# Last tiles transposed in PSUM banks of their own, first expert choice spread over the last slots, combine weights on ScalarE, and a 256-row slot last

**Profiler page.** How to read it: one execution, slowest core, us unless ns; L and a number is a source line. 1 busy time by engine, 2 the same in 40 slices (tenths; PEclk the granted TensorE clock), 3 DMA queues, 4 the chain that set the end, 5 groups by cost and what they waited for, 6 DMA issues and landing times.

```text
span 748.4 us, 19660 instructions
## 1 busy us (share of the span) xinstructions
PE 632.9 (85%) x6956; PEld 509.6 (68%) x6956; DVE 521.7 (70%) x1404; ACT 382.3 (51%) x995; POOL 410.1 (55%) x437
## 2 busy tenths in 40 slices
PE   2934789989998873159999999999999999999991
PEld 1412456656666562038898989989898998989891
DVE  9963998998899877955566665656666565666651
ACT  2753778878788863244444444434434443443430
POOL 6053699998999990023344455354535535454333
PEclk9975655565556655569999999999999999999996
DMA  9824888997898961193696968779696877959552
GB/s 293 291 67 126 230 278 276 311 283 226 284 315 280 283 213 49 21 378 121 204 343 188 277 196 284 260 236 333 182 292 199 288 237 245 329 165 314 188 118 22
DMA packets 83587, 172.60 MB, mean 231 GB/s; under 512 B 14305, under 2 KB 47970, under 8 KB 83490
## 3 DMA queue, kind: packets, MB, share of 16 engines
q1 hardware_dynamic: 61570, 133.42, 53.8%
q0 software_dynamic: 13216, 17.87, 12.6%
q10 hardware_dynamic: 8704, 20.06, 7.0%
HBM read 133.69 MB, written 38.14 MB: 230 GB/s over the span
## 4 chain that ended last, share of the span: by engine, by line
PE 55%; POOL 21%; DVE 9%; issue 7%; DMA 3%; ACT 3%; SPq 1%; POOLq 0%; DVEq 0%; ACTq 0%
PE bank L1118 47%; POOL whl L516 8%; POOL x L749 3%; POOL vp L597 2%; POOL x L752 2%; PE bank L1112 2%; POOL qE L613 2%; POOL kw L605 2%; DMA out<-res,TS 2%; DVE rowjb L237 1%; PE bank L1161 1%; PE bank L330 1%; DVE R L994 1%; DMA EB<-e_d 1%; ACT qT L313 1%
## 5 line engine op out<-in xcount | busy, mean ns | idle before, releaser
L1118 PE MATMUL bank<-xh,w 128*128 128x256 bf16 (+2 forms) x2024 | 255.5, 246 | 1.1 <-DVE xl L1186 1.1
L1118 PE MATMUL bank<-xl,w 128*128 128x256 bf16 (+2 forms) x1012 | 217.0, 246 | 0.0
L1100 POOL DMA_INDIRECT out<-res,TS x73 | 115.3, 1579 | 147.7 <-DMA out<-res,TS 83.2
L1214 ACT ACTIVATE sg<-bank 128x256 f32<-128x256 f32 (+2 forms) x236 | 83.4, 353 | 209.2 <-PE bank L1118 209.2
L1118 PEld LDWEIGHTS bank<-xh,w 128*128 128x128 bf16 x2024 | 168.4, 98 | 15.6 <-issue 1.3
L1093 POOL DMA_INDIRECT xg<-y_d,TG x73 | 71.6, 981 | 123.6 <-DVE cwt L1181 61.8
L1264 DVE TENSOR_TENSOR hf<-sg,bank 128x256 f32<-128x256 f32 (+1 forms) x180 | 69.9, 388 | 82.7 <-ACT sg L1214 81.7
L1118 PE MATMUL bank<-w,hh 128*128 128x256 bf16 x756 | 122.9, 273 | 0.0
L516 POOL TENSOR_TENSOR whl<-wst,whl 128x408 bf16<-128x408 f32 x96 | 96.3, 1027 | 38.7 <-ACT whl L501 38.7
L1118 PEld LDWEIGHTS bank<-xl,w 128*128 128x128 bf16 x1012 | 97.5, 98 | 6.9
L1118 PE MATMUL bank<-w,hlo 128*128 128x256 bf16 x315 | 85.9, 273 | 0.0
(11 more groups left out here) (218 smaller groups left out, 1105.3 us busy)
## 6 DMA issues: line engine op xcount, KB each, us to landing
w<-w_d SPq DMA_DIRECT2D x37, 1408.0 KB
w<-w_d SPq DMA_DIRECT2D x37, 768.0 KB, 7.5
wst<-in_wts SPq DMA_DIRECT2D x32, 612.0 KB, 5.9
w_d<-whl ACTq DMA_DIRECT2D x32, 612.0 KB, 7.2
vb<-in_kv SPq DMA_DIRECT2D x8, 528.0 KB, 5.1
xa<-in_x SPq DMA_DIRECT2D x8, 512.0 KB, 7.9
kT<-in_kv SPq DMA_DIRECT2D x8, 512.0 KB, 8.8
xc<-in_x SPq DMA_DIRECT2D x8, 512.0 KB, 8.1
```

The source lines that it names most:

```text
L1100: nc.gpsimd.indirect_dma_start(out, bass.IndirectOffsetOnAxis(ap=TS[a:z, c:c + 1], axis=0), res[s % 3][a:z, j, :], None, bounds_check=TOK ...
L1118: mm = nc.tensor.matmul(dst, l, r, start=(n == 0), stop=(n == len(pairs) - 1))
L1214: nc.scalar.activation(sg[n % 2][0:K, 0:W], bank[0:K, 2 + n % 4, 0:W], ACT.Silu).then_inc(f_sg, 1)
```

**Old kernel.**

- time, median of 3 runs: 750.1 us (749.66 to 751.5)
- profiled execution: 750.19 us, span in the trace 748.4 us
- mean granted TensorE clock: 0.821
- PE / DVE / ACT / POOL busy: 85% / 70% / 51% / 55% of the span

**Reference program.**

```python
x = x + tanh(g_xattn) * xattn(layernorm(x), ctx, ctx, ...)   # 8 heads, causal, gated
y = layernorm(x)
scores = sigmoid(y @ gate.T + bias)                          # 4096 x 9
top, selected = top_k(scores, 2)
top = top / (sum(top) + 1e-20)
cw = einsum('tk,tke->te', top, one_hot(selected, 9))
for e in range(9):                                           # hidden width 704
    h = silu(y @ w1[e].T) * (y @ w3[e].T)
    out = out + cw[:, e:e+1] * (h @ w2[e].T)
return x + tanh(g_ffn) * out
```

**Patch.** Four things are changed. The last four tiles are transposed into banks 4 to 7, and their logits go to bank 0, each bank behind a wait for its last reader; in the last slots the transpose stands ahead of the logits of the tile before. The choice for tiles 0 to 23 is cut into pieces (`r_sigmoid_dve`, `r_max_dve`, `r_first_dve`, `r_mark_dve`) that VectorE runs between the last slots. The combine weights are made by 64 activations on ScalarE, kept apart for first and second choice (a row of `y_d` has 18 of them behind the 256 features, where it had 9 and padding to 16), and `Mb` is made before the normalisation. In the tables `TG`, which the gathers read, is made before `TS`, and the two products and reductions of `pk` become one of each. Last, the final round of sets runs 512, 128, 64, 256 in place of 512, 256, 128, 64, and the two halves of the last slot have banks, waits and scatters of their own.

```diff
 NAHEAD = 3
-YW = D + 16
+YW = D + 2 * NE
...
     nc.scalar.activation(rs[:, r, lo:hi], lv[:, r, lo:hi], ACT.Exp, scale=-0.5).then_inc(c_rs, 1)
+def turned_y(t):
+    return bank[:, 3 if t < NT - NC else 4 + t % NC, 0:KD * P]
+def logits(b, c=0, n=NC):
+    first = (LG0 if b < NB - 1 else 0) + c * NE
+    return bank[:, 3 if b < NB - 1 else 0, first:first + n * NE]
...
     ge(act, c_lp, t - 1)
-    nc.scalar.copy(yT[t % 2][:, :, :].rearrange("p k t -> p (k t)"), bank[:, 3, 0:KD * P]).then_inc(c_yc, 1)
+    nc.scalar.copy(yT[t % 2][:, :, :].rearrange("p k t -> p (k t)"), turned_y(t)).then_inc(c_yc, 1)
...
     ge(act, c_lp, NC * (b + 1))
-    nc.scalar.copy(lg[:, b * NC:(b + 1) * NC, :].rearrange("p c e -> p (c e)"),
-                   bank[:, 3, LG0:LG0 + NC * NE]).then_inc(c_lg, 1)
+    nc.scalar.copy(lg[:, b * NC:(b + 1) * NC, :].rearrange("p c e -> p (c e)"), logits(b)).then_inc(c_lg, 1)
...
     ge(pe, c_y, t + 1)
-    ge(pe, c_yc, t)
+    if t < NT - NC:
+        ge(pe, c_yc, t)
+    else:
+        ge(pe, b_C, 2 * NT)
+        ge(pe, b_st, 3 * NB)
     for k in range(KD):
-        mm = nc.tensor.transpose(bank[:, 3, k * P:(k + 1) * P], y[:, t % NC, k * P:(k + 1) * P], identf[:, :])
+        mm = nc.tensor.transpose(turned_y(t)[:, k * P:(k + 1) * P], y[:, t % NC, k * P:(k + 1) * P], identf[:, :])
...
     ge(pe, c_yc, t + 1)
-    ge(pe, c_lg, b)
+    if b < NB - 1:
+        ge(pe, c_lg, b)
+    else:
+        ge(pe, b_D, 2 * NT)
     for k in range(KD):
-        mm = nc.tensor.matmul(bank[:, 3, LG0 + c * NE:LG0 + (c + 1) * NE], yT[t % 2][:, k, :], wr[:, k, :],
+        mm = nc.tensor.matmul(logits(b, c, 1), yT[t % 2][:, k, :], wr[:, k, :],
...
         b_dl_pe(pe, t + 3)
+    if t >= NT and t - 4 < NT:
+        c_T_pe(pe, t - 4)
...
         c_lg_pe(pe, t - 5)
-    if 0 <= t - 4 < NT:
+    if 0 <= t - 4 < NT and t < NT:
...
 def slot_act(act, t):
+    if t >= NT and t - 5 < NT:
+        c_yc_act(act, t - 5)
...
         b_vh_act(act, t + 1)
-    if 0 <= t - 5 < NT:
+    if 0 <= t - 5 < NT and t < NT:
...
         b_c_dve(dve, t + 2)
+    if t == NT:
+        r_max_dve(dve, 0, 0)
+    if t == NT + 1:
+        r_mark_dve(dve, 0, 0)
...
 Mk = sb("Mk", [P, 2, NE, NT]); Mb = sb("Mb", [P, NE, NT], BF16)
-cwm = sb("cwm", [P, 2, NT, NE]); cw16 = sb("cw16", [P, NT, 16])
+cwk = sb("cwk", [P, NT, 2, NE])
...
     nc.scalar.activation(er[:, a:z, :], zr[:, a:z, :], ACT.Exp, scale=-1.0).then_inc(r_act, 1)
-def r_choose_dve(dve, i):
...
+def r_top_step(dve, ins, i, n):
+    ins.then_inc(r_top, 1)
+    dve.wait_ge(r_top, i * NTOP + n)
+def r_wide(i, v):
+    return v.unsqueeze(2).to_broadcast([P, PARTS[i][1] - PARTS[i][0], NE])
+def r_rev(i):
+    return revj[:, :].unsqueeze(1).to_broadcast([P, PARTS[i][1] - PARTS[i][0], NE])
+def r_sigmoid_dve(dve, i):
     V = nc.vector
     a, z = PARTS[i]
     dve.wait_ge(r_act, 2 * i + 2)
+    r_top_step(dve, V.tensor_scalar(sr[:, a:z, :], er[:, a:z, :], 1.0, None, ALU.add), i, 1)
+    r_top_step(dve, V.reciprocal(sc[:, a:z, :], sr[:, a:z, :]), i, 2)
+def r_max_dve(dve, i, k):
+    V = nc.vector
+    a, z = PARTS[i]
+    s = (sc, s2)[k][:, a:z, :]
+    r_top_step(dve, V.tensor_reduce(V1[:, k, a:z], s, AX.X, ALU.max), i, 6 * k + 3)
+    r_top_step(dve, V.tensor_tensor(sr[:, a:z, :], s, r_wide(i, V1[:, k, a:z]), ALU.is_equal), i, 6 * k + 4)
+def r_first_dve(dve, i, k):
+    V = nc.vector
+    a, z = PARTS[i]
+    r_top_step(dve, V.tensor_tensor(er[:, a:z, :], sr[:, a:z, :], r_rev(i), ALU.mult), i, 6 * k + 5)
+    r_top_step(dve, V.tensor_reduce(W1[:, k, a:z], er[:, a:z, :], AX.X, ALU.max), i, 6 * k + 6)
+def r_mark_dve(dve, i, k):
+    V = nc.vector
+    a, z = PARTS[i]
+    mk = Mk[:, k, :, a:z].rearrange("p e t -> p t e")
+    r_top_step(dve, V.tensor_tensor(mk, r_wide(i, W1[:, k, a:z]), r_rev(i), ALU.is_equal), i, 6 * k + 7)
+    if k == 0:
+        r_top_step(dve, V.scalar_tensor_tensor(s2[:, a:z, :], mk, -4.0, sc[:, a:z, :], ALU.mult, ALU.add), i, 8)
+def r_cw_act(act):
+    act.wait_ge(r_ck, 1)
+    for t in range(NT):
+        for k in range(2):
+            ins = nc.scalar.activation(cwk[:, t, k, :], Mk[:, k, :, t], ACT.Identity, scale=ck[:, k, t:t + 1])
+    ins.then_inc(r_cw, 1)
...
     r_score_dve(dve, 1)
-    r_choose_dve(dve, 1)
+    r_sigmoid_dve(dve, 1)
+    for k in range(2):
+        r_max_dve(dve, 1, k)
+        r_first_dve(dve, 1, k)
+        r_mark_dve(dve, 1, k)
     dve.wait_ge(r_top, 2 * NTOP)
+    V.tensor_tensor(Mb[:, :, :], Mk[:, 0, :, :], Mk[:, 1, :, :], ALU.add).then_inc(r_mb, 1)
...
     step(V.reciprocal(rd[:, :], den[:, :]))
-    step(V.scalar_tensor_tensor(ck[:, :, :], V1[:, :, :], tg[:, 1:2], rd[:, :].unsqueeze(1).to_broadcast([P, 2, NT]),
-                                ALU.mult, ALU.mult))
-    V.tensor_tensor(Mb[:, :, :], Mk[:, 0, :, :], Mk[:, 1, :, :], ALU.add).then_inc(r_mb, 1)
-    for k in range(2):
-        step(V.tensor_tensor(cwm[:, k, :, :], Mk[:, k, :, :].rearrange("p e t -> p t e"),
-                             ck[:, k, :].unsqueeze(2).to_broadcast([P, NT, NE]), ALU.mult))
-    V.memset(cw16[:, :, NE:16], 0.0).then_inc(r_cw, 1)
-    V.tensor_tensor(cw16[:, :, 0:NE], cwm[:, 0, :, :], cwm[:, 1, :, :], ALU.add).then_inc(r_cw, 1)
+    V.scalar_tensor_tensor(ck[:, :, :], V1[:, :, :], tg[:, 1:2], rd[:, :].unsqueeze(1).to_broadcast([P, 2, NT]),
+                           ALU.mult, ALU.mult).then_inc(r_ck, 1)
...
     step(V.tensor_tensor(past[:, :, :, :], past[:, :, :, :], jmp[:, :, :].unsqueeze(3).to_broadcast([P, NL - 1, NE, NT]), ALU.mult))
+    dve.wait_ge(r_id, 1)
+    V.tensor_scalar(eoff[:, :], bank[0:1, 4, 0:NSET], float(WE), None, ALU.mult).then_inc(r_eoff, 1)
...
         step(V.tensor_tensor(pos2[:, :, :], pos2[:, :, :], past[:, l, :, :], ALU.add))
-    for k in range(2):
-        step(V.tensor_tensor(pk[:, k, :, :], Mk[:, k, :, :], pos2[:, :, :], ALU.mult))
-        step(V.tensor_reduce(pk1[:, k, :], pk[:, k, :, :].rearrange("p e t -> p t e"), AX.X, ALU.add))
+    step(V.tensor_tensor(pk[:, :, :, :], Mk[:, :, :, :], pos2[:, :, :].unsqueeze(1).to_broadcast([P, 2, NE, NT]), ALU.mult))
+    step(V.tensor_reduce(pk1[:, :, :], pk[:, :, :, :].rearrange("p k e t -> p k t e"), AX.X, ALU.add))
...
         r_onehot_dve(dve, i)
-        if i == 0:
-            dve.wait_ge(r_id, 1)
-            V.tensor_scalar(eoff[:, :], bank[0:1, 4, 0:NSET], float(WE), None, ALU.mult).then_inc(r_eoff, 1)
...
     dve.wait_ge(r_tab, 3)
+    odd = slice(NQ - CAP[-1] // 2, NQ)
+    V.tensor_scalar(TG[:, 0:NQ], T1[:, :], -1.0, 0.0, ALU.add, ALU.max).then_inc(r_tab, 1)
+    V.tensor_scalar(TG[0:SIZE[-1], NQ:], T1[SIZE[-1]:P, odd], -1.0, 0.0, ALU.add, ALU.max).then_inc(r_tab, 1)
     V.tensor_scalar(tA[:, :], T1[:, :], 0.0, SKIP, ALU.is_equal, ALU.mult).then_inc(r_tab, 1)
-    V.tensor_scalar(TG[:, 0:NQ], T1[:, :], -1.0, 0.0, ALU.add, ALU.max).then_inc(r_tab, 1)
-    odd = slice(NQ - CAP[-1] // 2, NQ)
-    V.tensor_scalar(TG[0:SIZE[-1], NQ:], T1[SIZE[-1]:P, odd], -1.0, 0.0, ALU.add, ALU.max).then_inc(r_tab, 1)
...
 Slot = namedtuple("Slot", "set kind n tiles groups n0")
-SEQ = [(3, 0)] + [(l, i + (l == 3)) for i in range(CAP[0]) for l in range(4)]
+SEQ = [(3, 0)] + [(l, i + (l == 3)) for i in range(CAP[0]) for l in ((0, 1, 2, 3) if i < CAP[0] - 1 else (0, 2, 3, 1))]
...
     ge(pool, f_out, landed(s - 1))
-    ge(pool, f_res, s + 1)
+    if s < NS - 1:
+        ge(pool, f_res, s + 1)
     for j, (c, a, z) in enumerate(SL[s].tiles):
+        if s == NS - 1:
+            ge(pool, f_rl, j + 1)
...
         mm.then_inc(f_l1, 1)
+def summed(s, j):
+    return bank[:, 0 if s == NS - 1 and j == 0 else 6 + s % 2, j * D:(j + 1) * D]
...
         else:
-            mm = products(bank[:, 6 + w, j * D:(j + 1) * D], [(l, wt[:, v, c0:c0 + D]) for l, v, c0 in pairs])
-    mm.then_inc(f_y, 1)
+            mm = products(summed(s, j), [(l, wt[:, v, c0:c0 + D]) for l, v, c0 in pairs])
+        if s == NS - 1:
+            mm.then_inc(f_yl, 1)
+    if s < NS - 1:
+        mm.then_inc(f_y, 1)
...
     ge(dve, f_cws, s - 1)
-    V.tensor_tensor(cwt[w][a:z, 0:nj, :], xg[s % 3][a:z, 0:nj, D:D + NE], TE[a:z, k:k + 1, :].to_broadcast([z - a, nj, NE]),
+    V.tensor_tensor(cwt[w][a:z, 0:nj, :, :], xg[s % 3][a:z, 0:nj, D:YW].rearrange("p j (k e) -> p j k e", k=2),
+                    TE[a:z, k:k + 1, :].unsqueeze(1).to_broadcast([z - a, nj, 2, NE]),
...
         for u in range(2):
-            ins = V.tensor_reduce(cws[w][u * SM:(u + 1) * SM, 0:1], cwt[w][a:z, 0:1, :], AX.X, ALU.add)
+            ins = V.tensor_reduce(cws[w][u * SM:(u + 1) * SM, 0:1], cwt[w][a:z, 0:1, :, :].rearrange("p j k e -> p j (k e)"), AX.X, ALU.add)
     else:
-        ins = V.tensor_reduce(cws[w][:, 0:nj], cwt[w][:, 0:nj, :], AX.X, ALU.add)
+        ins = V.tensor_reduce(cws[w][:, 0:nj], cwt[w][:, 0:nj, :, :].rearrange("p j k e -> p j (k e)"), AX.X, ALU.add)
...
     a, z = sl.tiles[0][1:]
-    ge(dve, f_y, s + 1)
+    if s < NS - 1:
+        ge(dve, f_y, s + 1)
...
         for j in range(len(sl.tiles)):
```

(50 more changed lines are left out.)

**Predicted.** One dependent chain between attention and expert stage, and serial scatters at the end, were taken to set the time. Gains of 3.4 + 1.8 + 0.4 + 0.6 + 5.0 = 11.2 us, less a little, gave 739.5 us (736 to 744).

**Effect.** About level: a run takes 0.49% less time than it did.

| | before | changed |
|---|---|---|
| median | 750.1 us | 747.0 us (745.9 to 747.28, 5 runs) |
| ratio | | 0.9951, 95% interval 0.9936 to 0.9966 |
| profiled execution | 750.19 us, span 748.4 | 745.9 us, span 744.1 |
| granted TensorE clock, mean | 0.821 | 0.825 |

The account below looks back on a forecast made before the run.

Parts of the forecast that it names:

- a little: Loss set against the summed gains: the 64 activations, wider rows, and the early expert stage where gathers meet weight loads.
- The strongest way to the other side: 64 activations, 22 us, hold up one-hot copies and weight loads; over 11 us given back, 753 us; slower by over 0.3%: 0.03.
- The last tiles: Before the routing: with a bank of its own, the last tile's transpose follows the normalised tile at once; 3.4 us gained.
- The routing: After Mb, the scan waits only for the ranking matmuls, 1.8 us; one pk product and reduction 0.4, TG before TS 0.6.
- The end: Last slots: small slots' scatters hide under the last 256 rows' products; 5.0 us back, with about 1.6 us of exposed evictions.
- The middle: Last tiles and routing before the expert stage: 3.4, 1.8, 0.4 and 0.6 us, together 6.2 us.

**Why the prediction was wrong.**

The forecast was 739.5 us (736 to 744), a gain of 10.6; the kernel took 747.0 us, a gain of 3.1. Its main mechanisms happened and were sized well up to the gathers, the indirect DMAs that fetch the rows of the first expert slots. The step that failed is the price of making the combine weights on ScalarE: it was put at under 1 us together with two other terms, and was about 5 us by the medians. A second term, the gain at the end of the kernel, was sized about 2 us too high.

**Main cause: the combine weights come late, and their store collides with the weight loads, and these with the gathers.** The forecast let "a little" be lost to the 64 activations, the wider rows and the gathers meeting weight loads: about 0.6 us. In the trace the activations take 12.85 us in a row, and the store of the combine weights is issued at 309.2 us where it was at 301.6. It lands in 11.5 us where it took 4.5, and from 312 to 320 us the DMA engines move only 51 and 117 GB/s. The loads of the first expert weights, issued 1.5 us behind the store, do most of their work from 320 us to past 336 us, over the first gathers. The first gather is issued 5.8 us sooner than before, but the second slot is turned on TensorE only 2.8 us sooner. With the weights made by two products on VectorE again and nothing else altered, not even the layout of 72 B pieces, the kernel took 742.21 us: about 5 us less than the changed kernel's 747.0 and 747.66 us in two groups of runs. That is the price of making the weights on ScalarE at that place. The traces locate 3.2 us of it: from the start of `Mb`, the table that the ranking reads, to the turning of the second slot it is 36.22 us with the products on VectorE and 39.44 us in the changed kernel. Where the rest lies is not shown; the profiled execution with the products on VectorE was the slowest of its four (743.69 us), that of the changed kernel the fastest of its five (745.9).

**How the store and the loads share the loss.** In the changed kernel the weight loads stand behind the late store in SyncE's queue. With the store moved to ScalarE's DMA queue they started at 304.7 us and not at 310.7, and the second slot was turned 5.51 us after the first gather's issue in place of 9.56: the hold in the queue is a real part of the loss. And yet the kernel took 749.07 us, as the store, now in competition with loads under way, needed 20.93 us, and the gathers wait for it too. So another queue does not help as long as the store comes late. ScalarE's lateness for the one-hot copies is small: the first starts at 308.99 us for an input ready at 307.90, and from the fourth on they keep pace with VectorE. The layout is a part: padded to 128 B the store lands in 5.0 us and the kernel took 745.92 us, beside 747.0 and 747.66.

The Trainium skill, page "DMA: Bandwidth & Descriptors", section "Queues, rings and completion order", says that each DMA engine takes turns between the queues that have work, a packet at a time. That fits the 20.93 us of the store on a queue of its own beside large loads; no run here shows the turns themselves. The same page, section "Issuing engines are not separate DMA queues", says that DMAs of different issuing engines run on the same 16 engines and interleave; this case's trace agrees, as the move to another queue saved nothing (749.07 against 747.66 us).

**The strongest way to the other side named this place.** The forecast priced the 64 activations at 0.35 us each, 22 us, with a wait for the one-hot copies and the weight loads, and 753 us. They took 0.20 us each (12.85 / 64), and the one-hot copies started 1.1 us late. The mechanism was seen and then left out of the sum. A check of what the DMA engines would carry at the new time of the store was the missing step.

**The last tiles: right.** Banks of their own for the last four transposed tiles were to give 3.4 us; the last logits are copied 3.28 us sooner.

**The routing: right in time of issue.** `Mb` first and the products gone from VectorE were to give 1.8 us; the scan gained 5.27 - 3.28 = 1.99 us. The fused `pk` steps and the gather table ahead of the scatter table, estimated at 0.4 and 0.6 us, gave 0.5 us together to the first gather (5.78 - 5.27); 0.35 us of the rest was lost while the one-hot steps waited for ScalarE.

**The end: right in kind, too large.** With the new order and the split last slot alone, on the kernel before, the time was 747.63 us beside 750.72, 3.1 us less and not 5.0. Two terms were mis-sized. TensorE waits 2.8 us for the last evictions (727.66 to 730.46 us), not 1.6. And the last scatter now moves 128 rows, which land in 3.8 us, where 64 rows landed in 2.6; the forecast counted only the time of issue. A third cost was not in the forecast at all: after the 2.8 us in which TensorE waits, its granted clock fell in three of the seven profiled executions with the new end (the lowest windows of 2 us read 0.50, 0.50 and 0.56). There the last scatter is issued 6.84 or 6.85 us after TensorE resumes, where it is 5.35 us with a clock of 1.00, 1.5 us more. How often this happens in unprofiled runs is not known.

**What the medians add up to.** The end alone gives 3.1 us, all that the whole change gives. The middle, forecast at 6.2 us, gives 5.4 us with the combine weights on VectorE (750.72 - 742.21 - 3.09) and about nothing with them on ScalarE; in the profiled executions of the kernel before and the changed one it is 1.6 us. These sums take the two parts as independent. In part open is the 1.2 us that the first 126 products of the second slot took longer in the changed kernel's profile (10.78 us against 9.61): they ran at a granted clock of 0.50, the lower level (1.2 GHz), from 336 to 340 us, after TensorE had been nearly idle. A second profile of the same kernel shows 9.47 us, with 0.50 only from 336 to 338 us, and the run with 64 B pieces made on VectorE 8.49 us at a clock of 1.00, so this differs between executions and is not shown to come from the change.

**What to carry to other kernels.**

Moving work to an engine that is idle takes it off the chain only if what depends on the result can wait too. Follow the output: here it is a DMA that has to land before the gathers, and making it 8 us later put it on top of the weight loads, which cost more than VectorE's 1.2 us of products. Before moving a store, lay its time beside the DMA share and the GB/s of that stretch, and price its pieces by a landing in the trace, not by its bytes. At the end of a kernel, count to the last landing, not to the last issue.

**What the runs showed of the hardware.**

A store of 4096 pieces lands in 4.5 us with 64 B pieces in rows of 1088 B and in 5.0 us with 128 B pieces in rows of 1152 B, but in 9.9 us with 72 B pieces in rows of 1096 B, mostly alone on the engines. The Trainium skill, page "DMA: Bandwidth & Descriptors", section "Specifications", puts the least size for line rate at 512 B, with read-modify-write below it. All three sizes lie below that, and yet the stores of 64 B and 128 B pieces take about half the time of the one of 72 B pieces. Whether it is the place of a piece in memory or its size was not tried. The store of 72 B pieces took 11.5 and 12.6 us with 6.7 MB of loads behind it on one queue, and 20.9 us on another queue beside loads under way.

64 activations of 9 elements each, with a scale read from SBUF, ran back to back in 12.85 us, 0.20 us each. From the figures of the Trainium skill, page "ScalarE: Activation LUTs", section "What ACT_TABLE_LOAD costs" (186 ns, 93 ns for an operand by pointer, 93 ns of overlap, 0.833 ns for an element), an estimate is 0.19 us each; the trace agrees.

Behind a wait of 2.8 us in the last slot TensorE's granted clock fell to or near the lower of its two levels in three of seven profiled executions (0.50, 0.50 and 0.56 of 2.4 GHz in the lowest windows of 2 us). In the other four it stayed at 1.00, and the last scatter was issued 1.5 us sooner, counted from the end of the wait.
